# Silu in one activation, normalised x on ScalarE, and the gate ahead of the spread weights in a two-layer macaron kernel

## The edit

u and z are each made by one Silu on ScalarE, and the halves set against the old form go. Normalised x is made on ScalarE as rstd * x + shift, for which VectorE makes shift = -mean * rstd. In a pair, VectorE multiplies Silu(h) by g first, and GpSimd multiplies by the spread weights after that; the down product waits for GpSimd. The first loads are issued in another order (the router's bias and the second chunk ahead of the second span of x, the selector between the third chunk and the fourth), and every row of PLAN has other numbers.

```diff
 PLAN = {
...
-        kinds = ["uh"] + ["cb"] * ((layer, k) != (1, SHARED_PAIR)) + ["ug", "ac", "down"]
+        kinds = ["uh", "ug", "ac"] + ["cb"] * ((layer, k) != (1, SHARED_PAIR)) + ["down"]
...
             load_chunk(0)
+            sp.dma_start(router_bias[:, 1, :], bias_dram.partition_broadcast(P)).then_inc(bias_loaded, 16)
+            load_chunk(1)
             load_x(1)
-            sp.dma_start(router_bias[:, 1, :], bias_dram.partition_broadcast(P)).then_inc(bias_loaded, 16)
+            load_chunk(2)
             sp.dma_start(sel[:, :], sel_dram).then_inc(sel_loaded, 16)
-            for j in range(1, STAGES):
-                load_chunk(j)
+            load_chunk(3)
...
-                    pe.wait_ge(act_done, s.b + 1)
+                    if s.scaled:
+                        by_pool, number = s.scaled
+                        pe.wait_ge(cb_pool if by_pool else cb_dve, number)
+                    else:
+                        pe.wait_ge(act_done, s.b + 1)
...
+                elif k == "ln_b":
+                    act.wait_ge(ln_shift, s.no + 1)
+                    for t in range(TILES):
+                        ins = nc.scalar.activation(xn[:, s.no % 2, t, :], x_of[s.span][:, t, :], ACT.Identity,
+                                                   scale=rstd[:, s.no % 2, t:t + 1],
+                                                   bias=shift[:, s.no % 2, t:t + 1])
+                    ins.then_inc(ln_xn, 1)
...
-                    nc.scalar.activation(zs[:, s.span], two(misc), ACT.Tanh, scale=0.5).then_inc(z_tanh, 1)
+                    nc.scalar.activation(zs[:, s.span], two(misc), ACT.Silu).then_inc(z_ready, 1)
+                    act.wait_ge(z_ready, s.span + 1)
+                    act.sem_inc(misc_free, 1)
...
-                    nc.scalar.activation(tanh_u, conv[(TAPS - 1) % 2], ACT.Tanh, scale=0.5) \
-                        .then_inc(tanh_ready, 1)
+                    nc.scalar.activation(u[:, s.span], conv[(TAPS - 1) % 2], ACT.Silu) \
+                        .then_inc(u_ready, 1)
...
-                    for t in range(TILES):
-                        ins = ts(xn[:, s.no % 2, t, :], x_of[s.span][:, t, :],
-                                 moments[:, s.no % 2, t, 0:1], rstd[:, s.no % 2, t:t + 1],
-                                 ALU.subtract, ALU.mult)
-                    ins.then_inc(ln_xn, 1)
+                    stt(shift[:, s.no % 2, :], moments[:, s.no % 2, :, 0], -1.0, rstd[:, s.no % 2, :],
+                        ALU.mult, ALU.mult).then_inc(ln_shift, 1)
...
                 elif k == "ac":
                     v = val[:, s.b % VAL_RING, :, :]
+                    dve.wait_ge(silu_done, s.b + 1)
+                    dve.wait_ge(g_full, s.b + 1)
                     if s.scaled:
-                        by_pool, number = s.scaled
-                        dve.wait_ge(cb_pool if by_pool else cb_dve, number)
-                        dve.wait_ge(g_full, s.b + 1)
                         tt(v, v, two(flow_ps[s.bank]), ALU.mult).then_inc(act_done, 1)
...
-                elif k == "m_z":
-                    dve.wait_ge(z_tanh, s.span + 1)
-                    stt(zs[:, s.span], zs[:, s.span], 1.0, two(misc), ALU.add, ALU.mult).then_inc(misc_free, 1)
...
-                elif k == "m_u":
-                    dve.wait_ge(tanh_ready, s.span + 1)
-                    stt(u[:, s.span], tanh_u, 1.0, conv[(TAPS - 1) % 2], ALU.add, ALU.mult) \
-                        .then_inc(u_ready, 1)
...
-                    pool.wait_ge(silu_done, s.b + 1)
+                    pool.wait_ge(act_done, s.b + 1)
                     pool.wait_ge(spread_full, s.spread_no)
                     tt(v, v, spread_of(s), ALU.mult).then_inc(cb_pool, 1)
```

More of the change, by code:

```diff
@@ L66 @@
 PLAN = {
[29 rows of a table removed]
[L96 to L100, removed]
[6 rows of a table removed]
-    "pairs": (21, 29, 49, 35, 53, 58, 32, 36, 52, 47, 68, 76, 45, 57, 66, 73, 77, 83, 62, 74, 90, 87, 96, 102,
[21 rows of a table removed]
-    "warm": (0, 1, 2, 4, 7, 8, 10, 12, 16, 24, 38, 42, 147, 199),
[29 rows of a table added]
+    "split": (50, 7, 15, 75, 14, 24, 85, 22, 25, 115, 36, 42, 129, 56, 54, 140, 77, 70, 141, 82, 76, 142, 96,
+        112, 143, 137, 126, 167, 139, 162, 188, 164, 179, 250, 176, 199, 201, 209, 208, 217,
+        238, 253, 289, 272),
+    "setup": (166, 494, 489, 496, 504, 512),
+    "warm": (2, 4, 5, 6, 8, 9, 26, 40, 55, 111, 134, 181, 202, 211),
+    "spread": (45, 49, 53, 59, 60, 63, 68, 78, 74, 86, 81, 90, 95, 98, 113, 127, 147, 146, 149, 152, 151, 154,
[6 rows of a table added]
+    "pairs": (13, 31, 18, 37, 52, 66, 30, 34, 43, 48, 57, 73, 33, 47, 51, 62, 64, 79, 58, 65, 61, 67, 69, 88,
[21 rows of a table added]
 }
@@ L265 @@
     "yt": ("pe", "dve"), "spread": ("pe", "act"), "warm": ("pe",),
-    "ln_a": ("dve",), "ln_p": ("pool",), "ln_b": ("dve",), "ln_c": ("pe", "act", "dve"),
+    "ln_a": ("dve",), "ln_p": ("pool",), "ln_b": ("dve", "act"), "ln_c": ("pe", "act", "dve"),
     "rt_a": ("pe", "act", "dve"), "rt_b": ("dve",), "rt_c": ("pe", "act"),
     "set_w": ("pe", "act", "dve"), "set_b": ("pe", "act"), "set_v": ("dve",),
-    "m_in": ("pe", "act"), "m_z": ("pe", "act", "dve"), "m_conv": ("dve",), "m_u": ("act", "dve"),
+    "m_in": ("pe", "act"), "m_z": ("pe", "act"), "m_conv": ("dve",), "m_u": ("act",),
     "m_xp": ("sp", "pe", "act"), "m_sp": ("act",),
@@ L298, in program_steps @@
                 last[s.kind] = s.span, s.n or s.t or 0
-            if e == "dve" and s.kind == "m_gate":
-                assert last["m_z"][0] >= s.span
     return order
@@ L420, in number @@
             s.buf, s.spread_no = uses[s.b]
-        if s.kind == "ac":
+        if s.kind in ("ac", "down"):
             s.scaled = None if (s.layer, s.k) == (1, SHARED_PAIR) else scaled[s.b]
@@ L475, in macaron_kernel @@
         rstd = sb("rstd", [P, 2, TILES])
+        shift = sb("shift", [P, 2, TILES])
         xn = sb("xn", [P, 2, TILES, DIM])
@@ L504, in macaron_kernel @@
         conv = work[:, 0], work[:, 1]
-        tanh_u = work[:, 2]
         dt_abs, dt_log, dt_relu = work[:, 0], work[:, 1], work[:, 2]
@@ L545, in macaron_kernel @@
             "misc_full misc_free mc_full mc_free "
-            "ln_stats ln_rstd ln_xn ln_hi gap_ready th_ready comb_ready comb_copied spread_full "
-            "warm_ready zeroed bias_ready bias_spread wf_split tap_done tanh_ready u_ready z_tanh dtlo_ready "
+            "ln_stats ln_rstd ln_shift ln_xn ln_hi gap_ready th_ready comb_ready comb_copied spread_full "
+            "warm_ready zeroed bias_ready bias_spread wf_split tap_done u_ready z_ready dtlo_ready "
             "bc_copied bc_stored abs_ready relu_ready exp_ready log_ready dt_ready "
@@ L556, in macaron_kernel @@
          misc_full, misc_free, mc_full, mc_free,
-         ln_stats, ln_rstd, ln_xn, ln_hi, gap_ready, th_ready, comb_ready, comb_copied, spread_full,
-         warm_ready, zeroed, bias_ready, bias_spread, wf_split, tap_done, tanh_ready, u_ready, z_tanh, dtlo_ready,
+         ln_stats, ln_rstd, ln_shift, ln_xn, ln_hi, gap_ready, th_ready, comb_ready, comb_copied, spread_full,
+         warm_ready, zeroed, bias_ready, bias_spread, wf_split, tap_done, u_ready, z_ready, dtlo_ready,
          bc_copied, bc_stored, abs_ready, relu_ready, exp_ready, log_ready, dt_ready,
@@ L918, in _ @@
                         act.wait_ge(bc_stored, 16 * s.span)
-                    nc.scalar.activation(dt_lo[:, :], misc[0:RANK, 0:W], ACT.Copy, scale=0.5) \
+                    nc.scalar.activation(dt_lo[:, :], misc[0:RANK, 0:W], ACT.Copy) \
                        .then_inc(dtlo_ready, 1)
-                    nc.scalar.activation(bc[:, 0, :], misc[32:32 + STATES, 0:W], ACT.Copy, scale=0.25)
-                    nc.scalar.activation(bc[:, 1, :], misc[64:64 + STATES, 0:W], ACT.Copy, scale=0.5) \
+                    nc.scalar.activation(bc[:, 0, :], misc[32:32 + STATES, 0:W], ACT.Copy)
+                    nc.scalar.activation(bc[:, 1, :], misc[64:64 + STATES, 0:W], ACT.Copy) \
                         .then_inc(bc_copied, 1)
@@ L1066, in _ @@
                     v = val[:, s.b % VAL_RING, :, :]
-                    dve.wait_ge(silu_done, s.b + 1)
+                    dve.wait_ge(act_done, s.b + 1)
                     dve.wait_ge(spread_full, s.spread_no)
@@ L1101, in _ @@
                     for h in range(HALVES):
-                        ins = ts(skip_diag[:, h, :], ident, d_skip[:, h, :], 0.5, ALU.mult, ALU.mult)
+                        ins = ts(skip_diag[:, h, :], ident, d_skip[:, h, :], None, ALU.mult)
                     ins.then_inc(diag_ready, 1)
@@ L1160, in _ @@
                     dve.wait_ge(mc_full, s.mc + 1)
-                    stt(y_in[:, s.span], zs[:, s.span], 0.5, two(m_c), ALU.mult, ALU.mult).then_inc(mc_free, 1)
+                    dve.wait_ge(z_ready, s.span + 1)
+                    tt(y_in[:, s.span], zs[:, s.span], two(m_c), ALU.mult).then_inc(mc_free, 1)
                     dve.wait_ge(mc_free, s.mc + 1)
```

## The program it belongs to

```python
x = x + 0.5 * ffn0(layernorm(x));  x = x + mamba(layernorm(x));  x = x + 0.5 * ffn0(layernorm(x))
x = x + 0.5 * ffn1(layernorm(x));  x = x + attn(layernorm(x));   x = x + 0.5 * ffn1(layernorm(x))

def layernorm(x): return (x - mean(x)) / sqrt(var(x) + 1e-5)
def ffn(x):            # 8 experts, top 2 by a router, softmax weights comb; ffn1 has a shared expert too
    y = einsum("neh,ehc->nec", silu(x @ W1) * (x @ W3), W2)
    return einsum("nec,ne->nc", y, comb)
def mamba(x):          # 256 inner channels, 16 states
    x_in, z = split(x @ W_in.T)
    u = silu(causal_conv4(x_in) + conv_b)
    dt_lo, B, C = split(u @ W_xproj.T)
    dt = softplus(dt_lo @ W_dt.T + b_dt)
    h[t] = h[t-1] * exp(dt[t] * A) + dt[t] * B[t] * u[t]
    y = sum(h * C) + u * D_skip
    return (y * silu(z)) @ W_out.T
```

## Baseline

| | |
|---|---|
| time, median of 3 runs | 286.99 us (285.37 to 307.75) |
| profiled execution | 286.92 us, span of its slowest core 285.1 us |
| cores | 280.9 to 285.1 us, mean granted TensorE clock 0.903 to 0.950 |
| TensorE products | busy 244.0 us, 86% |
| VectorE | 186.7 us, 65% |
| ScalarE | 146.6 us, 51% |
| GpSimd | 138.6 us, 49% |
| chain that ended last | TensorE 54%, VectorE 17%, issue 9%, DMA 8%, ScalarE 6%, GpSimd 5% |

### Its profile

One profiled execution on the slowest core, in us unless ns is written; L12 is line 12 of the kernel. 1 busy time (PEld: TensorE's weight loads), 2 busy tenths in 40 slices (PEclk: granted clock), 3 DMA queues, 4 the chain that ended last, 5 costly groups with the idle time before them and its releaser, 6 DMA issues.

```text
span 285.1 us, 4509 instructions; the slowest of 8 cores (280.9 to 285.1 us)
## 1 busy us (share of the span) xinstructions
PE 244.0 (86%) x1398; PEld 195.0 (68%) x1398; DVE 186.7 (65%) x490; ACT 146.6 (51%) x297; POOL 138.6 (49%) x124
## 2 busy tenths in 40 slices
PE   8598989774475876988999999995899999899995
PEld 6486877652131424754856999994898988798894
DVE  2627466547999978999997464355486673965223
ACT  1446554695354883587942644542942356414440
POOL 2005865339844567439740455462235537620651
PEclk9969997997959586699999999999599999999999
DMA  3842951054242460533200000000000000000001
GB/s 75 297 113 58 274 207 43 2 129 131 75 110 78 103 159 37 110 93 95 75 0 0 3 2 0 0 3 0 0 2 0 3 0 2 2 0 0 2 0 37
DMA packets 9511, 16.55 MB, mean 58 GB/s; under 512 B 1288, under 2 KB 2832, under 8 KB 9360
## 3 DMA queue, kind: packets, MB, share of 16 engines
q1 hardware_dynamic: 9488, 16.27, 20.7%
HBM read 15.94 MB, written 0.33 MB: 57 GB/s over the span
## 4 chain that ended last, share of the span: by engine, by line
PE 54%; DVE 17%; issue 9%; DMA 8%; ACT 6%; POOL 5%; SPq 0%; ACTq 0%; DVEq 0%; POOLq 0%
PE y L749 14%; PE flow L674 9%; PE flow L675 8%; PE flow L676 8%; DVE decay L1149 7%; DMA bc_sb<-bc_dram 5%; PE misc L727 3%; DVE scan L1156 3%; POOL scan L1244 2%; DMA stage<-split_dram 2%; POOL val L1235 2%; ACT decay L963 1%; PE m_c L798 1%; PE misc L674 1%; PE m_c L690 1%
## 5 line engine op out<-in xcount | busy, mean ns | idle before, releaser
L1235 POOL TENSOR_TENSOR val<-val,spread_w 128x512 f32<-128x512 f32 x56 | 71.8, 1289 | 68.4 <-ACT spread_w L880 50.4
L674 PE MATMUL flow<-xt_hi,w_hi 128*128 128x256 f32 x240 | 80.0, 333 | 2.6 <-DVE val L1076 1.5
L676 PE MATMUL flow<-xt_hi,w_lo 128*128 128x256 f32 x240 | 69.3, 289 | 0.0
L675 PE MATMUL flow<-xt_lo,w_hi 128*128 128x256 f32 x240 | 69.2, 289 | 0.0
L1076 DVE TENSOR_TENSOR val<-val,flow 128x512 f32<-128x512 f32 x56 | 38.2, 686 | 46.5 <-POOL val L1235 33.0
L749 PE MATMUL y<-val,w_down 128*128 128x256 f32 x240 | 61.2, 382 | 0.9 <-DVE val L1076 0.7
L674 PEld LDWEIGHTS flow<-xt_hi,w_hi 128*128 128x128 f32 x240 | 47.6, 198 | 8.1 <-issue 3.2
L1244 POOL TENSOR_TENSOR scan<-dtu,bc_sb 128x512 f32<-128x512 f32 x32 | 40.0, 1272 | 20.4 <-PE m_c L798 10.6
L798 PE MATMUL m_c<-scan,const 128*128 128x512 f32 x64 | 39.4, 731 | 11.9 <-DVE scan L1156 11.9
L675 PEld LDWEIGHTS flow<-xt_lo,w_hi 128*128 128x128 f32 x240 | 47.5, 198 | 1.1 <-issue 0.5
L676 PEld LDWEIGHTS flow<-xt_hi,w_lo 128*128 128x128 f32 x240 | 47.1, 196 | 0.0
(11 more groups left out here) (150 smaller groups left out, 291.3 us busy)
## 6 DMA issues: line engine op xcount, KB each, us to landing
bc_sb<-bc_dram SPq DMA_DIRECT2D x32, 256.0 KB, 3.8
stage<-split_dram SPq DMA_DIRECT2D x15, 256.0 KB, 5.0
w_down<-down_dram SPq DMA_DIRECT2D x1, 1152.0 KB, 8.9
w_down<-down_dram SPq DMA_DIRECT2D x1, 768.0 KB, 9.0
sel<-sel_dram SPq DMA_DIRECT2D x1, 288.0 KB, 6.8
stage<-split_dram SPq DMA_DIRECT2D x1, 264.0 KB, 6.4
proj<-proj_dram SPq DMA_DIRECT2D x1, 257.5 KB, 4.6
x<-x_dram SPq DMA_DIRECT2D x2, 128.0 KB, 4.8
```

What stands on the lines that cost most here:

```text
L674: nc.tensor.matmul(out, w[0], xs[0], start=True, stop=False)
L675: nc.tensor.matmul(out, w[0], xs[1], start=False, stop=False)
L676: return nc.tensor.matmul(out, w[1], xs[0], start=False, stop=True)
L1235: tt(v, v, spread_of(s), ALU.mult).then_inc(cb_pool, 1)
```

## Measured

The kernel now needs 1.4% less time.

The changed kernel took 282.25 us (median of 4 runs, 281.25 to 284.12) against 287.43 us for the kernel before (four runs, 285.37 to 307.75): a ratio of 0.986 [0.983, 0.990], 1.4% faster. Some runs of a kernel, the 307.75 us among them, fall into a slower state in which cores show a lower granted clock, and ratios here are taken without them, so they are not the quotients of the medians. The profiled execution's longest span is 279.5 us (285.1 before).

A forecast was written before the change was run, and what follows sets the result against it. VectorE was taken to set the pace from 75 to 135 us, TensorE from 135 us; -2.5 - 2 - 1.5 + 1.3 - 3.1 + 2.5 = -5.3 us from 286.99 gave 281.7, with shortened stalls 281.0 us, range 274 to 288.

The forecast's parts named there:

- Early start: At the start, TensorE idle 5.3 us; bank released before the weighting lets pairs run ahead of routing: -2.5 us.
- Two norms, one u and one z product off VectorE between 75 and 135 us: VectorE, 75 to 135 us: 4 x 0.53 + 2 x 0.68 us leave it, less two small shift operations: -3.1 us.
- Four table loads: ScalarE, around second span's u and first span's z: Silu amid decay Exps adds 5.1 us of loads, half counted: +2.5 us.
- 2 us in the stretch from 190 us and 1.5 us elsewhere: TensorE idle time, 4.0 us of it from 190 us, shortens as pairs run before routing: -2 and -1.5 us.
- The last pair: End of kernel: weighting between gate and down product, hidden by the ring of four values except here: about +1.3 us.
- The strongest way to slower: Scan chain and calls' ends: four bare loads, weighting delays of 1.3 us each, about +6 us net; slower by over 2%: 0.08.

## Looking back

### Why the prediction was right in sign and range, and which steps of it failed

The prediction was 281.0 us, range 274 to 288, with 0.50 for faster by over 2% and 0.42 for within 2%; the kernel took 282.25 us, 1.4% faster (ratio 0.986 [0.983, 0.990]), so the less likely of these two came. Sign and range held; the sum behind them did not hold term by term.

Below, a gate product is VectorE's product of Silu(h) and g, a weighting GpSimd's product with the spread routing weights, and the numbers of stretches are means over the eight cores of one profiled execution of each kernel.

**The main cause.** The gain is made ahead of the first scan and nowhere else: the first call's update of x came 3.1 us earlier (34.6 for 37.7 us) and the first scan another 2.1 us (23.9 us behind that update for 26.0). The remaining 216 us did not change by more than 0.5 us.

The 3.1 us belong to the pair order together with its new places in the program: with all moves between engines undone and order and places kept, the update still came at 34.8 us; with the moves alone, in the old places, at 38.5; with the pair order alone, in the old places, at 39.3; with the first loads in the old order, at 34.7. (The new places with the old pair order were not tried. By the program they could not run: TensorE would wait for a bank that only a later spread product in its own order sets free.)

The 2.1 us need the new places and the Silu of the first span's u together. In the new places with Silu the way from that update to the first scan took 23.7 to 24.1 us in four kernels, with Tanh and a VectorE product 28.0 and 28.3 us in two; in the old places it took 25.8 to 26.2 us in three, with Silu or without. With the first span's u alone made by Tanh and a VectorE product again, the kernel took 286.96 us against 286.33 beside it for the kernel before, ratio 1.002 [1.000, 1.005]: the whole gain was gone, 4.4 us of it on that way. VectorE, in order, stood 2.30 us for the Tanh ahead of two gate products; their flow banks stayed taken and TensorE stood 2.76 us. The product stood directly behind the conv there. In the kernel before it stood behind the two gate products, and that place was not tried in the new list, so what of the 4.4 us is the place's is not shown.

**Early start, forecast 2.5 us.** The step said that pairs would run ahead of their routing because the bank is released before the weighting. It does: VectorE's first gate product stood 6.37 us for GpSimd and started at 22.74 us before (core 2):

```profile
22.74 0.69 DVE L1076 TENSOR_TENSOR val<-val,flow 128x512 f32<-128x512 f32 x1 [6.37 <-POOL val L1235]
```

It starts at 16.19 us now, while the first routing weights are copied only at 21.70 us:

```profile
16.19 0.69 DVE L1084 TENSOR_TENSOR val<-val,flow 128x512 f32<-128x512 f32 x1
21.70 0.60 ACT L890 ACTIVATE spread_w<-misc 128x512 f32<-128x512 f32 x1 [0.53 <-PE misc L726]
```

It brought 3.1 us, and not by the release alone, as the runs just told show.

**The way to the first scan, no term forecast.** This is the step that was missing: the sum priced u's VectorE product at 0.68 us in the second span and left out the first span, where u stands in the chain that starts the scans. What counted was not its duration but what stood behind it in VectorE's order.

**Two norms, one u and one z product off VectorE between 75 and 135 us, forecast 3.1 us.** Came in part as work, and not as time. From the first scan to the second span's product with silu(z) (its gate) VectorE was busy 81.7 us before and 78.7 after, 3.0 us less in a range that holds one norm and one z product more than the forecast counted. But the way from the one to the other took 88.6 us before and 88.5 after. The step that failed is that VectorE alone sets the pace there: what it no longer worked, it waited, above all for ScalarE's decays, 5.5 us for 2.1 up to the first span's gate. The move of the norm is worth something, 2.5 us by the sum of the stretches when it is undone alone (284.54 us, ratio 0.996 [0.993, 0.998]), but spread over the second to the last stretch.

**Four table loads, forecast +2.5 us.** The loads came, 1.28 us each, and the charge held in size. With z of the first span and u of the second by Tanh, so without the four loads, VectorE waited 3.2 us for decays up to the first span's gate instead of 5.5, 2.3 us less. The longest of these waits on core 2 of the kernel after, 2.12 us, stands behind the pair of loads about z (ScalarE, then VectorE):

```profile
61.62 1.28 ACT L920 ACT_TABLE_LOAD   x1
62.91 0.60 ACT L920 ACTIVATE zs<-misc 128x512 f32<-128x512 f32 x1
63.62 0.17 ACT L966 ACTIVATE carry<-decay 128x2 f32<-128x2 f32 x1
63.89 1.28 ACT L975 ACT_TABLE_LOAD   x1
```

```profile
66.09 1.28 DVE L1148 TENSOR_TENSOR_SCAN decay<-decay,scan 128x256 f32<-128x256 f32 x2 [2.12 <-ACT decay L975]
```

Going back to Tanh does not pay all the same: VectorE's busy time in that stretch was 3.3 us longer in that run, the stretch took 44.5 us instead of 43.7 and the kernel 283.97 us.

**2 us in the stretch from 190 us and 1.5 us elsewhere.** Failed. From the second span's gate to the last update 127.8 us became 128.4, and TensorE idled 6.8 us there where it had idled 6.5. VectorE's waits for weightings, 18.8 us there before, are gone, but TensorE is the engine that paces this part (25.00 us busy of the 25 from 165 us), and what it waits for most is normalised x, 4.0 us for 2.9. Pairs that run ahead do not bring that sooner.

**The last pair, forecast +1.3 us.** Held in size: from the end of the last gate product to the start of the last update it is 3.6 us now (273.18 to 276.78) and was 2.6 (279.86 to 282.46), with a weighting of 1.26 us in between.

**The number came near by luck.** The sum was -5.3 us, and the last update of x starts 4.7 us earlier. But of the 3.5 us that TensorE was to gain behind its start, about 0.4 came, once the last pair's 1.0 us is counted by itself, and 2.1 us came on the way to the first scan, where no term stood.

**The strongest way to slower, 293 us,** four loads bare in the chain of scans and late weightings with nothing to fill TensorE, did not happen in the changed kernel, but late weightings are what the pair order in the old places brought: 307.67 us, with TensorE standing 13.1 us for GpSimd ahead of its down products. The moves in the old places took 292.97 us; a scan waited 1.99 us behind two loads there, no longer than in the changed kernel, and most of the loss lies behind the second span's gate (132.1 us for 127.8), its cause open.

### What to carry to other kernels

When an operation moves off an in-order engine, look at what stands behind it in that engine's program, not at its duration: a 0.69 us product cost 4.4 us where it waited for another engine ahead of two products that free TensorE's banks. A change of order and a change of engines can each cost time and gain together, so read a list of places as part of the change and try the parts both alone and left out. Where two engines take turns, work taken off one can come back as its waiting for the other: VectorE worked 3.0 us less between the first scan and the second span's gate and idled 2.9 us more. And compare two kernels between operations that both have, not between fixed times, when one of them runs ahead.

### What the runs showed of the hardware

A tap of the conv, a VectorE operation with both tensor inputs in SBUF, took three times as long where it met GpSimd. The conv's six taps ahead of the first scan took 3.48 us in the kernel before, with a weighting on GpSimd beginning among them at 48.15 us (core 2), and 2.46 us in the kernel after, with GpSimd idle. How much of the 2.1 us by which the way to the first scan became shorter is owed to that is not shown. The tap's line in the kernel before, and in the kernel after (ns, min/median/max):

```profile
L1118 DVE SCALAR_TENSOR_TENSOR work<-x_in,vec,work x12: 472/474/1501, 47.5 to 88.6; 128x256 f32<-128x256 f32 x12
```

```profile
L1124 DVE SCALAR_TENSOR_TENSOR work<-x_in,vec,work x12: 476/480/481, 44.1 to 82.6; 128x256 f32<-128x256 f32 x12
```

One tap of twelve took 1501 ns instead of 474 (1498 to 1504 ns on each of the eight cores). The Trainium skill, page "SBUF — State Buffer", section "Who interferes with whom", says that a VectorE instruction with two SBUF inputs contends with a GpSimd instruction that reads SBUF, and that issue order decides which of the two blocks. The trace agrees: the long tap started 0.12 us behind the weighting of 1.34 us and took an extra 1.03 us. The norm shows the like on VectorE, where six of its 24 tiles took 548 to 1424 ns, each while GpSimd ran; ScalarE's have no such tail (before on VectorE, after on ScalarE):

```profile
L1007 DVE TENSOR_SCALAR xn<-x,moments,rstd x24: 321/342/1424, 5.4 to 256.3; 128x128 f32<-128x128 f32 x24
```

```profile
L868 ACT ACTIVATE xn<-x,shift,rstd x24: 477/483/495, 5.7 to 251.0; 128x128 f32<-128x128 f32 x24
```

So the mean of 534 ns from which the prediction priced the norm is 342 ns in the median and some long waits; on ScalarE a tile is slower in the median and never long.

TensorE's clock: behind 3.6 us with 0.73 us of products, in the run with the first u by Tanh, the granted clock was 0.88 in the next 2.1 us and 0.58 in the 3.5 us after them, that is, partly at the lower of its two levels (1.2 GHz; 1.00 is the upper, 2.4 GHz), and the same flow products took 0.41 us in place of 0.28.
